# A decoder block: query blocks over plain keys in the second score pass, a context stored transposed, and a new order of work

### What does this kernel compute?

```python
x = x + attn(layernorm(x), ...)              # top-k over M, softmax(Q K^T / 4) V, then W_o
x = x + xattn(layernorm(x), ctx, ctx, Wq, Wk, Wv)
x = x + ffn(layernorm(x), gate_w, ...)       # softmax gate, top 2 of 8, three layers

def xattn(q, k, v, Wq, Wk, Wv):
    qp = relu(einsum('bnd,od->bno', q, Wq))  # k and v are both the context
    kp = relu(einsum('bnd,od->bno', k, Wk))
    vp = relu(einsum('bnd,od->bno', v, Wv))
    E = 0.25 * einsum('bqhd,bkhd->bhqk', qh, kh)
    return einsum('bhqk,bkhd->bqhd', softmax(E), vh).reshape(B, N, -1)
```

### Which lines change?

The second score pass takes 128x256 blocks of queries of two heads (`qbd`, made by GpSimd, with the other head's rows zeroed) as the moving operand, over plain keys (`kT`, made by ScalarE) as weights. `kbd` stays for the first pass. The context comes in already laid out with its features on the partitions (`cT`), so its load, its transpose on TensorE and the copy by ScalarE fall away. The first loads are split into groups by semaphores, so that an engine waits for what it needs; the table of the exponential is asked for ahead of the first step; half of the pad rows are issued by ScalarE. The order of the pieces on all engines is changed. `qbd` and `kT` lie in the buffer of the experts' weights.

```diff
+        stage = w12[:, :, :].rearrange("p a n -> p (a n)")
+        qbd = {k: stage[:, n * 512:(n + 1) * 512].rearrange("p (c e l) -> p c e l", c=NC, e=2) for n, k in enumerate("bd")}
+        kT = {k: stage[:, (2 + n) * 512:(3 + n) * 512].rearrange("p (b c l) -> p b c l", b=2, c=NC)
+              for n, k in enumerate("bd")}
...
+            def query_blocks(k, t, p):
+                ge(pool, f"{k}_queries", t + 1)
+                ge(pool, f"{k}_scoresT", t)
+                pool.tensor_tensor(qbd[k], qT[k][:, p, :, :].unsqueeze(2).to_broadcast([128, NC, 2, L]),
+                                   hpair[:, :].unsqueeze(1).unsqueeze(3).to_broadcast([128, NC, 2, L]),
+                                   ALU.mult).then_inc(s(f"{k}_qbd"), 1)
...
             def scores_T(k, t, p):
                 ge(pe, f"{k}_mxT", t + 1)
+                ge(pe, f"{k}_qbd", t + 1)
...
-                for j in range(4):
+                for c in range(NC):
                     for r in range(4):
-                        mm(sc[:, 512 * r + L * j:512 * r + L * j + L], kbd[k][strip(r), p, j // 2, j % 2, 0:L],
-                           qT[k][strip(r), p, j // 2, :], start=True, stop=False)
-                    for r in range(4):
-                        last = mm(sc[:, 512 * r + L * j:512 * r + L * j + L], esel[strip(r), j, :], mxT[k][strip(r), :],
-                                  start=False, stop=True)
+                        mm(sc[:, 512 * r + 256 * c:512 * r + 256 * c + 256], kT[k][strip(r), p, c, :],
+                           qbd[k][strip(r), c, :, :], start=True, stop=False)
+                    for j in (2 * c, 2 * c + 1):
+                        for r in range(4):
+                            last = mm(sc[:, 512 * r + L * j:512 * r + L * j + L], esel[strip(r), j, :],
+                                      mxT[k][strip(r), :], start=False, stop=j % 2 == 1)
...
+                        act.activation(kT["b"][:, pA, c, :], m0[:, c * (L + UM):c * (L + UM) + L], ACT.Identity,
+                                       bias=bk_s[:, c:c + 1]).then_inc(s("b_keys"), 1)
...
+                    act.activation(kT["d"][:, pC, :, :], two(m2), ACT.Relu).then_inc(s("d_keys"), 1)
...
-                    sp.dma_start(cin[:, par, :], ctx[bass.ds(t, 1), :, :].rearrange("b p n -> p (b n)"))\
+                    sp.dma_start(cT[:, par, :, :], ctx[t, :, :, :])\
...
-                    turn(m2, cin[:, pC, :]).then_inc(s("e_transposed"), 1)
...
-                    act.activation(cT[:, :, :], two(m2), ACT.Copy).then_inc(s("e_cT"), 1)
...
+        def pads_out(eng, some):
+
+            eng.wait_ge(s("t_pads"), 1)
+            for e in some:
+                row = eng.value_load(pad_i[0:1, e:e + 1], min_val=0, max_val=NE * RC - TR)
+                eng.dma_start(rows_d[bass.ds(row, TR), :].rearrange("(p s) n -> p s n", s=TS), padrow[:, :, :])\
+                    .then_inc(s("pads_out"), 16)
...
+            pads_out(sp, range(0, NE // 2))
...
+            pads_out(act, range(NE // 2, NE))
...
-            act.wait_ge(s("const_in"), 16 * CONST)
             act.wait_ge(s("pool_const"), 1)
-            act.wait_ge(s("samp_ready"), 1)
+            act.activation(pe_[:, 0, 0:1], zero[:, :], ACT.Exp)
```

More of the change, by code:

```diff
@@ L110, in decoder_block @@
         xatt = sb("xatt", [128, D])
-        cin = sb("cin", [128, 2, D])
-        cT = sb("cT", [128, NC, L])
+        cT = sb("cT", [128, 2, NC, L])
         stl, agl, rsl = sb("stl", [128, 6]), sb("agl", [128, 2]), sb("rsl", [128, 4])
@@ L258, in _, with first_constants @@
         def _(sp):
-            for dst, src in ((ident[:, :], ident_d), (hpair[:, :], hpair_d),
-                             (esel_f, esel_d), (kcol[:, :], kcol_d), (tri_f[:, :], tri_d)):
-                sp.dma_start(dst, src).then_inc(s("const_in"), 16)
+            def first_constants():
+                for dst, src in ((ident[:, :], ident_d), (kcol[:, :], kcol_d)):
+                    sp.dma_start(dst, src).then_inc(s("eye_in"), 16)
+                with nc.allow_non_contiguous_dma(reason="small vectors, once"):
+                    sp.dma_start(bv_s[:, :], bv.rearrange("(a n) -> a n", a=1).to_broadcast([128, D])).then_inc(s("w_in"), 16)
+                for dst, src in ((hpair[:, :], hpair_d), (esel_f, esel_d), (tri_f[:, :], tri_d)):
+                    sp.dma_start(dst, src).then_inc(s("const_in"), 16)
             def late_constants():
@@ L289, in step @@
                         .then_inc(s(f"x_in{par}"), 16)
-                if is_int(u) and u == 1:
+                if u == 0:
+                    first_constants()
+                if u == 1:
                     late_constants()
@@ L296, in step @@
                     alone(sp)
-                    ge(sp, "e_transposed", t - 1)
+                    ge(sp, "e_projected", t - 1)
                     alone(sp)
-                    sp.dma_start(cin[:, par, :], ctx[bass.ds(t, 1), :, :].rearrange("b p n -> p (b n)"))\
+                    sp.dma_start(cT[:, par, :, :], ctx[t, :, :, :])\
                         .then_inc(s(f"ctx_in{par}"), 16)
@@ L342, in _ @@
                 sp.wait_ge(s(f"y_out{q}"), y_landed(NT - 1 - (NT - 1 - q) % TB + TB, q))
-        CONST, LATE = 12, 13
+        EYE, FIRST, CONST, LATE = 3, 4, 5, 13
         @block.gpsimd
@@ L379, in rstd @@
                 pool.tensor_tensor(rs[:, 3:4], rs[:, 2:3], rs[:, 1:2], ALU.mult).then_inc(s(f"{name}_rstd"), 1)
-            pool.wait_ge(s("const_in"), 16 * CONST)
+            def query_blocks(k, t, p):
[4 more added lines that the diff above has]
+                                   ALU.mult).then_inc(s(f"{k}_qbd"), 1)
             def step(u, i, par):
@@ L385, in step @@
                     pool.wait_ge(s("late_in"), 16 * LATE)
+                if u == 2:
+                    pool.wait_ge(s("samp_ready"), 2)
                 tC, pC, tG = u - 3, parity(par, 3), u - 5
@@ L440, in dispatch @@
                                                     xrow[:, j % 2, b, :], None).then_inc(s("dispatched"), 16)
+                if on(u - 2):
+                    max_parts("b", u - 2)
+                if on(u - 2):
+                    query_blocks("b", u - 2, par)
+                if on(tC):
+                    unselected()
+                if on(tC):
+                    residual()
                 if on(u):
                     rstd(agl, rsl, "l", u)
-                if on(u - 2):
-                    max_parts("b", u - 2)
+                if on(u - 4):
+                    query_blocks("d", u - 4, par)
+                if on(u - 4):
+                    max_parts("d", u - 4)
                 if gate:
                     counts()
[L448 to L453, removed]
                 if on(tG):
@@ L495, in _ @@
         def _(act):
-            for dst, src in ((wkv_s[:, :, 0:D], wk), (wkv_s[:, :, D:2 * D], wv), (wq_s[:, :, :], wq)):
-                act.dma_start(dst, src.rearrange("(c p) n -> p c n", p=128)).then_inc(s("const_in"), 16)
             with nc.allow_non_contiguous_dma(reason="small vectors, once"):
-                act.dma_start(bq_s[:, :], bq.rearrange("(c p) -> p c", p=128)).then_inc(s("const_in"), 16)
+                act.dma_start(idx_i[:, :], sidx.rearrange("(a n) -> a n", a=1).to_broadcast([128, U])).then_inc(s("eye_in"), 16)
+            for dst, src in ((wkv_s[:, :, D:2 * D], wv), (wq_s[:, :, :], wq)):
+                act.dma_start(dst, src.rearrange("(c p) n -> p c n", p=128)).then_inc(s("w_in"), 16)
+            with nc.allow_non_contiguous_dma(reason="small vectors, once"):
+                act.dma_start(bq_s[:, :], bq.rearrange("(c p) -> p c", p=128)).then_inc(s("w_in"), 16)
+                act.dma_start(wkv_s[:, :, 0:D], wk.rearrange("(c p) n -> p c n", p=128)).then_inc(s("const_in"), 16)
                 act.dma_start(bk_s[:, :], bk.rearrange("(c p) -> p c", p=128)).then_inc(s("const_in"), 16)
-                for dst, src, n in ((bv_s, bv, D), (idx_i, sidx, U)):
-                    act.dma_start(dst[:, :], src.rearrange("(a n) -> a n", a=1).to_broadcast([128, n])).then_inc(s("const_in"), 16)
-            act.wait_ge(s("const_in"), 16 * CONST)
             act.wait_ge(s("pool_const"), 1)
-            act.wait_ge(s("samp_ready"), 1)
+            act.activation(pe_[:, 0, 0:1], zero[:, :], ACT.Exp)
             def exp(k, t, half):
@@ L555, in queries_b @@
                 def queries_b():
+                    if u == 0:
+                        act.wait_ge(s("w_in"), 16 * FIRST)
                     ge(act, "b_values", u + 1)
@@ L563, in keys_b @@
                 def keys_b():
+                    if tA == 0:
+                        act.wait_ge(s("samp_ready"), 2)
                     ge(act, "a_projK", tA + 1)
@@ L569, in keys_b @@
                                            bias=bk_e[:, c, e:e + 1], scale=hpair[:, e:e + 1]).then_inc(s("b_keys"), 1)
[L571 to L574, removed]
-                    act.activation(cT[:, :, :], two(m2), ACT.Copy).then_inc(s("e_cT"), 1)
```

(86 more changed lines are left out.)

### What does the profiler show before the change?

The page is one execution under the profiler, slowest core; times in us unless marked ns, Lnnn a source line. Parts: engine busy times, 40 slices in busy tenths (PEclk is TensorE's granted clock), DMA queues, the critical chain, the costliest instruction groups (busy, mean ns, idle before and its releaser), DMA issues.

```text
span 1744.2 us, 58197 instructions
## 1 busy us (share of the span) xinstructions
PE 1623.0 (93%) x20037; PEld 1368.6 (78%) x20038; DVE 1038.2 (60%) x3060; ACT 1007.3 (58%) x2181; POOL 802.8 (46%) x1858
## 2 busy tenths in 40 slices
PE   4899999999999999999999999999765999999997
PEld 3688888888888888888888888888644888888886
DVE  2566666776667667666666776666533444444443
ACT  2576666666666666666666666666422444444443
POOL 1234444454444444444444454444332465555555
PEclk9999999999999999999999999999866999999999
DMA  2001111111111111111111111110053465655653
GB/s 82 17 21 39 35 34 33 40 48 33 33 39 36 33 39 39 42 33 39 33 36 33 39 46 35 33 39 30 20 201 115 81 104 90 92 92 91 95 87 54
DMA packets 73179, 94.25 MB, mean 54 GB/s; under 512 B 13168, under 2 KB 57456, under 8 KB 72944
## 3 DMA queue, kind: packets, MB, share of 16 engines
q0 software_dynamic: 26592, 34.18, 11.6%
q1 hardware_dynamic: 44704, 55.96, 11.1%
q10 hardware_dynamic: 1648, 0.94, 0.2%
HBM read 46.05 MB, written 46.81 MB: 53 GB/s over the span
## 4 chain that ended last, share of the span: by engine, by line
PE 74%; POOL 13%; issue 6%; DVE 4%; ACT 1%; DMA 1%; SPq 0%; POOLq 0%; ACTq 0%; DVEq 0%
PE sc L1129 7%; PE sc L1419 7%; PE sc L1438 7%; PE bank L1450 7%; POOL dispatched L439 6%; PE bank L1157 6%; PE sc L1112 6%; PE bank L1151 6%; PE bank L1164 5%; PE bank L1276 3%; PE bank L1283 3%; PE bank L1192 2%; PE bank L1203 2%; PE bank L1195 2%; PE bank L1409 2%
## 5 line engine op out<-in xcount | busy, mean ns | idle before, releaser
L770 DVE TENSOR_REDUCE xmx<-sc 128x16 f32<-128x2048 f32 x64 | 146.7, 2292 | 54.2 <-PE sc L1112 54.2
L770 DVE TENSOR_REDUCE mx<-sc 128x16 f32<-128x2048 f32 x64 | 145.7, 2276 | 37.1 <-PE sc L1112 37.0
L485 POOL DMA_INDIRECT out<-kbd,dest x72 | 112.5, 1563 | 112.0 <-DVE kbd L1086 70.6
L510 ACT ACTIVATE xprT<-sc 128x1024 f32<-128x1024 f32 x128 | 124.1, 1021 | 64.4 <-PE sc L1132 64.4
L439 POOL DMA_INDIRECT dispatched<-xrow,slot x128 | 127.7, 997 | 52.6 <-issue 50.8
L485 POOL DMA_INDIRECT out<-xkbd,dest x70 | 109.2, 1560 | 87.7 <-issue 52.3
L510 ACT ACTIVATE prT<-sc 128x1024 f32<-128x1024 f32 x128 | 124.0, 1021 | 25.6 <-PE sc L1132 25.6
L1438 PE MATMUL sc<-vh,w 128*128 128x256 f32 x568 | 134.5, 380 | 1.8 <-issue 1.3
L1450 PE MATMUL bank<-xall,xvh 128*128 x568 | 134.3, 379 | 1.0 <-issue 1.0
L425 POOL CAST xmxp<-xmx 128x16 bf16<-128x16 f32 x64 | 12.7, 198 | 246.2 <-DVE xmx L770 246.2
L1450 PEld LDWEIGHTS bank<-xall,xvh 128*128 128x128 f32 x568 | 107.8, 190 | 16.0 <-issue 1.4
(11 more groups left out here) (223 smaller groups left out, 4432.4 us busy)
## 6 DMA issues: line engine op xcount, KB each, us to landing
prT<-dispatched SPq DMA_DIRECT2D x36, 265.0 KB, 2.7
xprT<-dispatched SPq DMA_DIRECT2D x35, 265.0 KB, 2.7
xall<-in_x SPq DMA_DIRECT2D x64, 128.0 KB, 2.2
cin<-in_ctx SPq DMA_DIRECT2D x64, 128.0 KB, 2.4
out<-xall SPq DMA_DIRECT2D x64, 128.0 KB, 1.7
xall<-in_experts SPq DMA_DIRECT2D x8, 770.0 KB
dispatched<-padrow SPq DMA_DIRECT2D x9, 265.0 KB, 3.0
dispatched<-xrow,slot POOLq DMA_INDIRECT x128
```

The source lines that it names most:

```text
L485: pool.indirect_dma_start(out.rearrange("b p n -> (b p) n"), bass.IndirectOffsetOnAxis(ap=dest[:, q, sub:sub + 1], axis=0), y[q][:, sub, : ...
L510: act.activation(prT[k][:, 8 * half:8 * half + 8, :], sc[:, 1024 * half:1024 * half + 1024].rearrange("p (h l) -> p h l", h=H // 2), ACT.E ...
L770: dve.reduce_max(mx[k][:, :, :], sc[:, :].rearrange("p (r j l) -> p r j l", r=4, j=4), AX, negate=True)\
```

### How fast was the old version?

| | before |
|---|---|
| median of 3 runs | 1742.41 us (1740.69 to 1746.54) |
| profiled execution, its own time | 1746.02 us |
| its span | 1744.2 us |
| PE, PEld busy | 1623.0 us (93%), 1368.6 us (78%) |
| DVE, ACT, POOL busy | 1038.2 us (60%), 1007.3 us (58%), 802.8 us (46%) |
| share of PE in the chain that ended last | 74% |
| mean granted TensorE clock | 0.976 |

### Did it help?

The edit saved 2.5% of the run time.

The kernel after takes 1701.88 us (median of 4 runs, 1700.02 to 1705.65) against 1743.22 us for the kernel before beside it. The ratio is 0.9752, 95% interval 0.9735 to 0.9769: 41 us less.

A forecast was written before the change was run, and what follows sets the result against it. TensorE was taken to bound the 64-step main stage; 26 us there, 4 at the start and 3 from the pads made 33 us off 1742, so 1709 us, range 1690 to 1729.

The forecast's parts named there:

- The wait for the parts of the maximum: Main stage: TensorE's wait of 0.44 us in every second step should go, 0.1 us less allowing for GpSimd's extra work.
- The transposes turn into a wait: Cross attention: 0.38 us of transposes removed per step mostly becomes wait for the row maximum; 0.2 us gained with later statistics.
- Moments behind the top-k: VectorE: normalisation statistics moved behind the row maximum; 0.2 us a step together with the removed transposes.
- The wide second pass: Score passes: query blocks halve the matmuls, not their columns; 0.1 us less for a pass, 0.2 us a step.
- The allowance for ScalarE: Main stage: 26 of 32 us kept, because ScalarE gains plain key copies and its exponentials end later than PE needs.
- The start: Before the steps: table load of 1.28 us off the chain and some 3 us less waiting for twelve loads; 4 us.
- The pads: Before the first expert tile: eight pad issues, 8.88 us on one queue, go on two; about 3 us less.
- The strongest way to slower: GpSimd's two new products delay maxima or normalisations, PE waits 0.6 us more per step than saved; about 1775 us; slower 0.06.

The follow-up runs named there:

- the two moves on GpSimd and VectorE: Kernel before, with GpSimd making the b maximum's parts ahead of the statistics and VectorE's moments of the incoming entry behind the top-k: 1731.95 us, ratio 0.9899.
- the one move: Kernel before, with only GpSimd making the parts of the b maximum ahead of the statistics of the incoming entry: 1730.85 us, ratio 0.9903.

### Why the prediction held, and which of its terms were mis-sized

The time came out at 1701.9 us where 1709 us with a range of 1690 to 1729 us was forecast. The main cause is the order of the work, not the matmuls: with the new order alone, the kernel took 1719.6 us against 1746.8 us, 27 us less (ratio 0.9846), and 58 steps of the main stage took 1090.9 us instead of 1116.9. With the old second pass put back into the changed kernel the ratio to the kernel before was 0.9806 instead of 0.9752, so the query blocks over plain keys bring 9 to 12 us (58 steps: 1091.0 against 1079.3 us). The two, 26.0 and 11.7 us, account for the 37.6 us by which the 58 steps became shorter. With the context's transposes taken away alone it took 1746.3 us against 1747.0, so they bring nothing that can be measured. A step is long (20.20 us before, 19.08 after) when it holds a top-k of the self attention, and short (18.35 and 18.13) when not; the two kinds take turns. The terms one by one:

- **The wait for the parts of the maximum: mis-sized, and the largest miss.** GpSimd splits the maxima of the scores into parts, and TensorE waits for them before it turns them. The forecast took this wait as 0.44 us in every second step, from one row, and kept 0.1 us per step. With nothing changed but GpSimd making these parts ahead of the statistics, the kernel took 1730.9 us against 1747.0, and 58 steps 18.1 us less: 0.31 us per step. In long steps the time from the key projection to the turn of the maxima fell from 1.73 to 1.12 us, a stall of 0.61 us, not 0.44. The idle time in a row begins at the modelled end of the matmul before it, and so shows only part of a stall. Half of it was then given away again for extra work on GpSimd, which does not lie ahead of these parts.
- **The transposes turn into a wait: right, and more so than said.** 0.2 us per step was put on transposes and late moments together, and 0.32 us in steps with a top-k, none in the others, 0.16 us on average, was measured. None of it is the transposes': two of them put back into the changed kernel left it at 1702.8 us. The second pass of the cross attention overwrites scores that VectorE still reduces for 2.29 us, and it starts about 3.65 us after the first pass starts ahead of that reduction, in all steps of the kernel after and in the short ones of the kernel before (3.98 us in its long ones, where the statistics held VectorE up). PE work in that gap is free up to 0.4 us.
- **Moments behind the top-k: right, but not by itself.** With the two moves on GpSimd and VectorE the second pass started 0.33 us earlier in steps with a top-k, and yet the kernel took 1732.0 us, no less than with the one move (ratios 0.9899 and 0.9903). PE waited 5.6 us in 23 times for the context of the self attention, whose unselected part stood behind the late statistics. With the whole new order, which among others puts the unselected part ahead of them and the turn of the context behind the keys and values, the wait was gone and the long step took 19.22 instead of 19.49 us.
- **The wide second pass: right on PE, a little low, and partly paid back.** 0.1 us per pass was forecast and 0.13 us was measured (1.49 to 1.36). The columns are the same and the f32 matmul instructions half as many; the weights and the order of the `esel` matmuls differ too, and which of these makes the pass shorter is not shown. In long steps about half of the 0.27 us was lost again, 0.10 us of it to a new wait: 4 of 24 times PE waited for the marks of the selected queries (`selT`), which VectorE made in up to 1.09 instead of 0.215 us. Each of these four ran beside GpSimd's product for the query blocks and ended 0.07 to 0.08 us behind it. With the old second pass put back and the query blocks left out the most was 0.217 us.
- **The allowance for ScalarE: not needed.** 6 us were held back for later exponentials. PE waited 5.1 us for them before and 5.4 us after, from 300 to 1200 us, though ScalarE gained three copies per step and lost one.
- **The start: right in size, but hardly there in this pair of profiles.** 4 us were forecast, from the table load and the wait for the loads. The table load left the chain, VectorE's first instruction on data came at 6.81 instead of 10.16 us, and PE's first matmul at 11.17 instead of 16.64 us, but the first score pass only at 29.61 instead of 30.15 us. PE ran slowly for longer: the same eight matmuls of the key projection took 1.38 us at 23.49 before, and 2.51 us at 18.37 after. How long it runs slowly differs between profiles. In the five profiled kernels with the old loads the first score pass starts at 30.15 to 34.61 us, the middle one at 31.33; in the three with the new loads at 26.50 to 29.61 us, the middle one at 27.49. The middle ones are 3.8 us apart, though these kernels differ in more than their loads. The Trainium skill, "TensorE: Matmul & The Clock Gate", Part 1, "What's actually happening", says that the array starts at 1.2 GHz, is released to 2.4 GHz by activity, and that the moment varies between runs. The halved speeds agree; the clock column of the profile does not show them, as it gives 1.00 for both stretches.
- **The pads: mis-sized.** 3 us were forecast from the issues, 8.88 us on one queue. The issues are now 4.85 us on each of two. From the pads' row numbers to the first tile load the chain took 13.2 us before (1313.51 to 1326.69) and 12.3 us after (1273.02 to 1285.28): 0.9 us. It is 13.1 to 13.5 us in all five profiled kernels with one queue and 12.3 to 12.9 us in the three with two. The wait moved from issuing to landing, where SyncE waits 5.1 us for the pads' transfers instead of 2.0. The other 3 us of the 4.0 between the last first pass and the first tile lie before that, up to the pads' row numbers (80.6 us before, 77.5 us after). This stretch takes 77.0 to 82.3 us in the five kernels with one queue and 77.5 to 81.9 us in the others, so no part of the change is shown to be its cause.

The strongest way to slower, GpSimd's new products delaying PE by 0.6 us more than is saved in each step, did not come: they take 1.05 us each, not the 1.4 us estimated, the first stands behind the parts of the self attention's maximum, and they cost about 4 us in all. The forecast was 7 us too high, because it kept 26 us for the main stage where the 63 steps gave 36.8. That it was not further off is in part luck: in the pair of profiles the start fell 3.5 us short of its term and the pads 2 us, against the 10.8 us by which the main stage was put too low, and within the main stage the wait for the parts was put at a third of what it gave.

### What carries over to other kernels?

Before work is taken off the busiest engine, look for what its next piece waits on, by the distance from start to start: work that stands in front of a fixed release time was free here (0.4 us of it in each step), and its removal became a wait. On the engines beside it, put the short links that the busy engine waits for ahead of all that is only needed later, and judge such moves together, since one alone may only pass the wait on (here ratios 0.9899 for two moves and 0.9846 for the whole order). Read a stall from starts, not from the idle figure of one row.

### What did the runs show of the hardware?

VectorE's small instructions can be held by a long one of GpSimd. The gate's product of 128x16 took 174 ns before. In the kernel after it stands beside GpSimd's product of 128x512. By tile (ns, least, median, most), before and after:

```profile
L822 DVE TENSOR_TENSOR probs<-pe_,gr x23: 174/174/176, 333.1 to 1180.9; 128x16 f32<-128x16 f32 x23
L853 DVE TENSOR_TENSOR probs<-pe_,gr x24: 832/835/1020, 326.2 to 1182.3; 128x16 f32<-128x16 f32 x24
```

The timeline shows the two side by side, the product on VectorE ending as the one on GpSimd does:

```profile
623.53 1.04 POOL L398 TENSOR_TENSOR w<-qT,hpair 128x512 f32<-128x512 f32 x1
623.57 0.17 DVE L851 RECIPROCAL gr<-gs 128x2 f32<-128x2 f32 x1
623.77 0.83 DVE L853 TENSOR_TENSOR probs<-pe_,gr 128x16 f32<-128x16 f32 x1
...
624.64 0.24 DVE L858 MAX8 pt<-probs 128x8 f32<-128x8 f32 x2
```

The reciprocal, 0.17 us within the same product, is not held. The Trainium skill, "GPSIMD Engine Reference", section 1 "Specifications", says that GpSimd shares its SBUF interfaces with VectorE and contends with VectorE's instructions in a two-port mode or with two SBUF inputs. The gate's product has two such inputs and agrees. `selT` (32x128) has one; it took 0.82 to 1.09 us in the four cases in which GpSimd's product had started ahead of it. In eighteen of the other twenty the product started 0.03 to 0.06 us behind it, and it took at most 0.22 us, as in the two that met no product: what started first ran through. No run here shows whether `selT` was in such a mode. What it costs is a matter of place: the gate's product is off PE's path, while `selT`, on it, cost PE 2.5 us in four waits from 300 to 1200 us.
